# Feed-forward two tiles later behind its attention, with zero-tile matmuls in TensorE's waits

## What was changed

LAG is 4 instead of 2, so each tile's feed-forward runs two tiles later beside the attention of other tiles. The loop does tiles 9 to 12 in two trips instead of 7 to 12 in three. The lists of head and tail are new on all engines. TensorE gets matmuls of a zeroed bf16 tile in its waits in the head; they write banks that the next real matmul starts anew. Two steps on VectorE get one more wait, outside the loop, for the reader of the buffer that they write.

```diff
-LAG = 2
-FIRST_LOOP, TRIPS = 7, 3
+LAG = 4
+FIRST_LOOP, TRIPS = 9, 2
...
+        heat = sb("heat", [P, 4 * P], BF16)
...
+            pool.memset(heat[:, :], 0.0).then_inc(s_heat, 1)
...
             def norm_q_mean(n, p):
+                if isinstance(n, int):
+                    done(dve, q_xn, 1, n - 2)
...
             def x1_mean(n, p):
+                if isinstance(n, int):
+                    done(dve, b_xn, 1, n - 2)
...
+            def spin(o):
+
+                pe.wait_ge(s_heat, 1)
+                for _ in range(2):
+                    pe.matmul(o[:, :], heat[:, 0:P], heat[:, :], start=True, stop=True)
+
+            def spin_start():
+                spin(psS[0])
+
+            def spin_scores(n, g):
+                free(pe, *(((s_ex, NG, n, g - 1),) if g >= 2 else ((s_ex, NG, n - 1, g + 3),)))
+                spin(psS[g % 2])
...
             def head():          # TensorE
 
+                spin_start()
+                spin_start()
+                spin_start()
+                spin_start()
+                spin_start()
                 context_T()
                 keys_proj()
+                spin_start()
+                spin_scores(0, 0)
                 xn_T(0, 0)
                 q_proj(0, 0)
+                spin_scores(0, 0)
+                scores(0, 0, 0)
+                scores(0, 0, 1)
                 xn_T(1, 1)
                 values_in(0)
                 values_in(1)
-                scores(0, 0, 0)
-                scores(0, 0, 1)
+                scores(0, 0, 2)
+                scores(0, 0, 3)
                 q_proj(1, 1)
...
+                scores(1, 1, 2)
+                spin_scores(1, 3)
+                scores(1, 1, 3)
...
             def head():          # VectorE
 
+                rows_fill()
                 context_out()
-                rows_fill()
+                keys_bias()
+                keys_rounded()
+                keys(0)
                 norm_q_stats(0, 0)
                 norm_q_mean(0, 0)
-                keys_bias()
                 norm_q_stats(1, 1)
+                norm_q_mean(1, 1)
+                keys_rest()
                 norm_q_apply(0, 0)
-                norm_q_mean(1, 1)
-                keys_rounded()
-                keys_rest()
-                keys(0)
...
             def tail():          # TensorE, its end
...
                 x_T(14, 0)
                 gate_up(14, 0, 0)
                 gate_up(14, 0, 1)
                 gate_up(14, 0, 2)
+                down_all(12, 0)
                 x_T(15, 1)
-                down_all(12, 0)
+                hidden_T(13, 1, 0)
+                hidden_T(13, 1, 1)
                 gate_up(15, 1, 0)
                 gate_up(15, 1, 1)
                 gate_up(15, 1, 2)
-                hidden_T(13, 1, 0)
-                hidden_T(13, 1, 1)
-                down_all(13, 1)
                 hidden_T(14, 0, 0)
                 hidden_T(14, 0, 1)
+                down_all(13, 1)
                 down_all(14, 0)
```

More of the change, by code:

```diff
@@ L348, in _ @@
             run(iteration, sp)
-            for n in range(7, TILES):
+            for n in range(5, TILES):
                 store(n, n % 2)
@@ L545, in head @@
                 xn_out(5, 1)
-                weights_down(0)
+                exps(4, 0, 0)
                 probs_out(3, 1, 1)
                 probs_out(3, 1, 2)
-                x_magic(0)
-                exps(4, 0, 0)
-                exps(4, 0, 1)
+                q_rounded(5, 1)
+                exps(4, 0, 1)
+                exps(4, 0, 2)
+                att_out(3, 1)
+                probs_out(4, 0, 0)
+                exps(4, 0, 3)
+                xn_out(6, 0)
+                probs_out(4, 0, 1)
+                probs_out(4, 0, 2)
+                x_magic(0)
+                weights_down(0)
+                exps(5, 1, 0)
+                exps(5, 1, 1)
+                q_rounded(6, 0)
+                probs_out(5, 1, 0)
+                att_out(4, 0)
+                exps(5, 1, 2)
+                exps(5, 1, 3)
+                xn_out(7, 1)
                 weights_down(1)
                 weights_down(2)
+                probs_out(5, 1, 1)
+                probs_out(5, 1, 2)
+                exps(6, 0, 0)
+                exps(6, 0, 1)
                 x_hi(0, 0)
-                q_rounded(5, 1)
-                exps(4, 0, 2)
-                att_out(3, 1)
+                x_magic(1)
+                exps(6, 0, 2)
+                exps(6, 0, 3)
+                q_rounded(7, 1)
                 tanh(0, 0, 0)
                 tanh(0, 0, 1)
-                exps(4, 0, 3)
-                x_magic(1)
-                xn_out(6, 0)
+                probs_out(6, 0, 0)
+                att_out(5, 1)
                 tanh(0, 0, 2)
[L564 to L569, removed]
+                xn_out(8, 0)
+                probs_out(6, 0, 1)
+                probs_out(6, 0, 2)
+                exps(7, 1, 0)
+                exps(7, 1, 1)
                 x_hi(1, 1)
+                x_magic(2)
                 h_magic(0, 0)
-                exps(5, 1, 2)
+                exps(7, 1, 2)
+                exps(7, 1, 3)
                 tanh(1, 1, 0)
-                att_out(4, 0)
-                probs_out(5, 1, 0)
-                exps(5, 1, 3)
+                q_rounded(8, 0)
+                att_out(6, 0)
                 tanh(1, 1, 1)
+                probs_out(7, 1, 0)
                 tanh(1, 1, 2)
@@ L580, in head @@
                 h_out(0, 0, 1)
[L581 to L586, removed]
+                xn_out(9, 1)
+                exps(8, 0, 0)
+                exps(8, 0, 1)
+                probs_out(7, 1, 1)
+                probs_out(7, 1, 2)
+                q_rounded(9, 1)
+                x_hi(2, 0)
                 h_magic(1, 1)
-                exps(6, 0, 2)
-                exps(6, 0, 3)
-                x_hi(2, 0)
+                probs_out(8, 0, 0)
                 tanh(2, 0, 0)
-                att_out(5, 1)
-                q_rounded(7, 1)
-                probs_out(6, 0, 0)
+                att_out(7, 1)
+                h_out(1, 1, 0)
                 tanh(2, 0, 1)
+                h_out(1, 1, 1)
                 tanh(2, 0, 2)
-                h_out(1, 1, 0)
-                h_out(1, 1, 1)
+                exps(8, 0, 2)
+                exps(8, 0, 3)
             def iteration(i, par):
@@ L637, in tail @@
[L637 to L647, removed]
+                x_hi(7, 1)
+                h_magic(6, 0)
+                exps(13, 1, 2)
+                exps(13, 1, 3)
+                tanh(7, 1, 0)
@@ L648, in tail @@
+                q_rounded(14, 0)
+                tanh(7, 1, 1)
+                probs_out(13, 1, 0)
+                att_out(12, 0)
                 exps(14, 0, 0)
                 exps(14, 0, 1)
+                tanh(7, 1, 2)
+                x_magic(8)
+                h_out(6, 0, 0)
+                h_out(6, 0, 1)
+                exps(14, 0, 2)
+                xn_out(15, 1)
+                probs_out(13, 1, 1)
+                probs_out(13, 1, 2)
+                q_rounded(15, 1)
+                x_hi(8, 0)
@@ new lines, in tail @@
+                h_magic(7, 1)
+                exps(14, 0, 3)
+                probs_out(14, 0, 0)
+                x_magic(9)
+                tanh(8, 0, 0)
+                tanh(8, 0, 1)
+                att_out(13, 1)
+                tanh(8, 0, 2)
+                h_out(7, 1, 0)
+                h_out(7, 1, 1)
+                exps(15, 1, 0)
+                x_magic(10)
+                probs_out(14, 0, 1)
+                probs_out(14, 0, 2)
+                exps(15, 1, 1)
+                x_hi(9, 1)
@@ L650, in tail @@
+                h_magic(8, 0)
+                tanh(9, 1, 0)
+                probs_out(15, 1, 0)
+                att_out(14, 0)
+                exps(15, 1, 2)
+                exps(15, 1, 3)
+                h_out(8, 0, 0)
+                tanh(9, 1, 1)
+                tanh(9, 1, 2)
+                h_out(8, 0, 1)
+                x_magic(11)
+                probs_out(15, 1, 1)
+                probs_out(15, 1, 2)
+                h_magic(9, 1)
+                x_hi(10, 0)
                 tanh(10, 0, 0)
-                q_rounded(15, 1)
@@ L1015, in head @@
-                keys_rest()
-                keys(0)
+                weights_scale(0)
+                q_rest(0, 0)
+                norm_q_stats(2, 0)
+                norm_q_mean(2, 0)
                 norm_q_apply(1, 1)
[L1018 to L1021, removed]
                 norm_q_stats(3, 1)
+                weights_scale(1)
+                norm_q_mean(3, 1)
+                norm_q_apply(2, 0)
+                weights_add(0)
@@ L1038, in head @@
-                maxima(1, 1, 1)
+                norm_q_stats(4, 0)
+                norm_q_mean(4, 0)
+                norm_q_stats(5, 1)
+                values_mask(0)
+                weights_scale(2)
+                norm_q_apply(3, 1)
+                values_mask(1)
+                q_rest(1, 1)
```

(351 more changed lines are left out.)

505 lines of the change are left out of this document (182 added, 323 removed).

## What the kernel has to compute

```python
x = x + tanh(g_xattn) * attention(layernorm(x), ctx, ctx, Wq, bq, Wk, bk, Wv, bv, Wo, bo)
x = x + tanh(g_ffn) * ffn(layernorm(x), w_gate, w_up, w_down)

def ffn(x, w_gate, w_up, w_down):
    gate = fp4_linear(x, w_gate)
    y = fp4_linear(x, w_up)
    h = silu(gate) * y
    return fp4_linear(h, w_down)

def fp4_linear(x, w):
    return einsum('bsk,nk->bsn', fp4_quant_dequant(x), fp4_quant_dequant(w))

def fp4_quant_dequant(x):                    # blocks of 16
    scale = max(max(abs(xb)) / 6, 1e-12)
    return GRID[searchsorted(MID, abs(xb / scale))] * sign(xb / scale) * scale
```

## Baseline

| | us |
|---|---|
| median of 3 runs (lowest, highest) | 297.24 (294.55, 299.0) |
| the profiled execution | 295.46 |
| its span | 293.2 |
| TensorE matmul busy | 268.8 (92%) |
| VectorE busy | 249.7 (85%) |
| ScalarE busy | 165.5 (56%) |
| GpSimd busy | 134.2 (46%) |

### One profiled run, no edit

The page is one execution under the profiler, slowest core; times in us unless marked ns, Lnnn a source line. Parts: engine busy times, 40 slices in busy tenths (PEclk is TensorE's granted clock), DMA queues, the critical chain, the costliest instruction groups (busy, mean ns, idle before and its releaser), DMA issues.

```text
span 293.2 us, 5649 instructions
## 1 busy us (share of the span) xinstructions
PE 268.8 (92%) x1634; PEld 235.9 (80%) x1634; DVE 249.7 (85%) x713; ACT 165.5 (56%) x534; POOL 134.2 (46%) x161
## 2 busy tenths in 40 slices
PE   3599969899999999999999999999999999779866
PEld 3459859899998898989898989897988998558654
DVE  2949998999989688888888888889999998988991
ACT  1335676987777466666665656565675753322321
POOL 0844885343573345444444454547253534703700
PEclk9999797999999999999999999999999999968979
DMA  5990000000000000000000000000000000000001
GB/s 123 348 363 13 2 0 2 0 2 2 1 2 18 0 20 1 21 0 18 0 18 0 18 0 18 0 19 1 3 18 1 18 20 1 0 20 0 18 18 36
DMA packets 9052, 8.54 MB, mean 29 GB/s; under 512 B 1581, under 2 KB 8776, under 8 KB 9032
## 3 DMA queue, kind: packets, MB, share of 16 engines
q1 hardware_dynamic: 7255, 7.50, 8.1%
q10 hardware_dynamic: 1776, 0.79, 1.0%
HBM read 6.19 MB, written 2.10 MB: 28 GB/s over the span
## 4 chain that ended last, share of the span: by engine, by line
PE 45%; DVE 18%; issue 16%; POOL 15%; ACT 3%; DMA 1%; SPq 0%; POOLq 0%; DVEq 0%; ACTq 0%
PE psO L1694 8%; PE psT L1700 7%; PE psO L1686 7%; POOL ha L1473 5%; POOL hq L1476 5%; PE psO L1717 4%; DVE ha L880 3%; PE psG L1672 3%; PE psG L1673 2%; PE psG L1677 2%; PE psS L1652 2%; PE psS L1655 2%; PE psS L1658 2%; POOL ha L1484 1%; DVE wa L797 1%
## 5 line engine op out<-in xcount | busy, mean ns | idle before, releaser
L413 ACT ACTIVATE probs<-psS,negmax 128x77 f32<-128x77 f32 x256 | 60.8, 342 | 10.3 <-DVE negmax L836 10.3
L1694 PE MATMUL psO<-wdT,hT 128*128 128x256 f32 x192 | 46.6, 394 | 2.9 <-DVE X L884 2.2
L1694 PEld LDWEIGHTS psO<-wdT,hT 128*128 128x128 f32 x192 | 36.1, 196 | 9.8 <-DVE X L884 2.8
L1672 PE MATMUL psG<-wgh,xqh 128*128 128x512 f32 (+1 forms) x96 | 39.7, 413 | 3.6 <-DVE h L853 2.4
L1473 POOL TENSOR_TENSOR ha<-hc,ha 128x704 f32<-128x704 bf16 x15 | 23.7, 1583 | 33.5 <-DVE ha L880 33.5
L1686 PE MATMUL psO<-vblk,pT 128*128 128x51 f32 x320 | 38.3, 271 | 0.5 <-DVE X L884 0.5
L1686 PEld LDWEIGHTS psO<-vblk,pT 128*128 128x128 f32 x320 | 37.8, 193 | 0.9 <-DVE X L884 0.9
L1673 PE MATMUL psG<-wgl,xqh 128*128 128x512 f32 (+1 forms) x96 | 37.0, 385 | 0.0
L486 ACT ACTIVATE th<-psG 128x256 f32<-128x256 f32 (+1 forms) x48 | 17.6, 371 | 30.7 <-PE psG L1677 30.5
L440 ACT ACTIVATE pT<-psT 128x512 f32<-128x512 f32 (+1 forms) x48 | 24.5, 527 | 16.0 <-PE psT L1700 15.7
L836 DVE TENSOR_REDUCE negmax<-psS 128x4 f32<-128x308 f32 x64 | 28.6, 470 | 5.4 <-PE psS L1658 5.1
(11 more groups left out here) (117 smaller groups left out, 629.3 us busy)
## 6 DMA issues: line engine op xcount, KB each, us to landing
out_x<-X SPq DMA_DIRECT2D x16, 128.0 KB, 1.7
X<-in_x SPq DMA_DIRECT2D x2, 512.0 KB, 9.9
wraw<-in_L_ffn_w_down SPq DMA_DIRECT2D x1, 704.0 KB, 9.0
wraw<-in_L_ffn_w_gate ACTq DMA_DIRECT2D x1, 640.0 KB, 8.7
wraw<-in_L_ffn_w_up SPq DMA_DIRECT2D x1, 640.0 KB, 7.4
X<-in_x SPq DMA_DIRECT2D x4, 128.0 KB, 6.0
X<-in_x SPq DMA_DIRECT2D x2, 256.0 KB, 9.2
vblk<-in_vmask SPq DMA_DIRECT2D x2, 255.0 KB, 7.1
```

The costliest lines, as they stand in the source:

```text
L413: ins = act.activation(probs[:, p, hd * S:(hd + 1) * S], psS[g % 2][:, k * S:(k + 1) * S], ACT.Exp, bias=negmax[:, p, hd:hd + 1])
L1672: pe.matmul(o, xqh[:, p, k], wgh[:, k, at:at + w], start=(k == 0), stop=False)
L1694: return pe.matmul(psO[1][:, 0:D], hT[:, p, c * P:(c + 1) * P], wdT[:, c, :], start=(c == first), stop=(c == last))
```

## Measured

The edit cost 5.5% of the run time.

The changed kernel takes 315.66 us (median of 10 runs, 310.12 to 319.48) against 296.98 us before: the ratio is 1.0549, with an interval from 1.0436 to 1.0661. The profiled execution took 310.24 us, with a span of 308.4 us.

The account below looks back on a forecast made before the run. The prediction took TensorE to bound the kernel, busy 268.8 of 293.2 us. It summed 2.3 (zero matmuls at the start) + 3 (attention work in the head) + 2 (tail) to about 7 us won, so 290 us, range 282 to 298.

Parts of the forecast that it names:

- TensorE bounds the kernel, and the change can only win in head and tail: Whole kernel: TensorE is busy 268.8 of 293.2 us; wins come only where it idles or runs slowly, in head and tail.
- Attention work stands in the stretch where the weight preparation starved TensorE: 3 us won: Head, from 40 us: 2.0 us idle and 1.7 us of slow clock; attention work there wins 3 of these 3.7 us.
- Zero matmuls warm the start: 2.3 us, half of the possible 4.7: Head, 13.75 to 23.69 us at half pace: keeping TensorE warm could save about 4.7 us, of which half was counted.
- The tail wins 2 us: Tail, 252 to 264 us: idle gaps and a clock of 0.50; more normalizing done ahead wins 2 us.
- The way to the other side, a feed-forward tail bound by VectorE, 304 us,: Tail: about four tiles at 1.5 to 2 us above TensorE's need, ending at 304 us; slower by over 2%: chance 0.13.

## Afterwards

### Why the prediction was wrong

The prediction was 290 us, in a range of 282 to 298; the kernel took 315.66 us, and 1.0549 times the kernel before.

The main cause is the new order of the steps in the first part of the head, for whose cost the prediction's sum has no term. It leaves TensorE in waits, and the clock falls among them. Without zero matmuls in either, the kernel with the new order took 315.55 us, and with the old order put back on the four engines for that part alone, the lag of four, the loop and the tail as changed, 296.95 us (ratio 1.0141). With zero matmuls in the waits of that old order it took 289.57 us (0.9812). The new order with zero matmuls in its waits took 307.48 us (1.0498). In the profiles the scores of tile 3 end at 76.8 us after the change and 61.1 us before, 15.7 us later; all that follows takes 231.6 and 232.1 us.

- **TensorE bounds the kernel, and the change can only win in head and tail.** This held as a description. From the end of tile 3's scores to the end of the kernel it takes 229.8 to 232.1 us in five profiles (before, changed, waits filled, old order, old order with zero matmuls), whatever stands in front. What it lacked was the reverse: in the head an order can also lose.
- **Attention work stands in the stretch where the weight preparation starved TensorE: 3 us won.** This is the step that failed: the head lost 15.7 us. The step counted the work that was there to fill a wait, and not which step each engine's list has next. The lists run in order. In the new one VectorE rounds weight pieces for 4.1 us before it takes tile 1's maxima, so TensorE waits 3.55 us for the exponentials. It works out the scales of two more pieces before the remainder that frees a bank, so TensorE waits 2.67 us. Four such waits between 37 and 60 us make 8.6 us, and from 43 to 65 us the granted clock is 0.54. From the end of tile 1's scores to the end of tile 3's it took 32.1 us, against 20.5 us in the old order at full clock and 27.0 us in the new one at full clock. So about 6.5 us of these 11.6 are order and 5.1 us the clock. This split is of one profile each, and the times of the runs don't confirm it: where the waits were filled, the clock fell in an earlier stretch. Only the last two of the four waits lie in this stretch. Against the kernel before, 5.3 of the 15.7 us stood already at the end of tile 1's scores, behind the first two waits and a wait of 4.1 us for the first normalized tile, which had been 1.40.
- The Trainium skill, page "TensorE: Matmul & The Clock Gate", section "HAM oscillation — how this bites in real kernels", describes a kernel in which a wait for a DMA between groups of matmuls throttles the clock again, and the next group starts cold. The trace agrees in part: behind two waits for ScalarE, 20 value matmuls took 4.34 us that take 2.33 us at full pace, but the first scores matmul behind the 3.55 us wait took 0.38 us, against 0.82 us behind the second wait.
- **Zero matmuls warm the start: 2.3 us, half of the possible 4.7.** In this kernel they won nothing that shows: without any of them it took 315.55 us. The first query projection still took 2.05 us, behind a wait of 4.1 us (1.40 before): VectorE's new list takes the keys ahead of the first normalized tile. The mechanism was right: in the old order, with zero matmuls in later waits as well, that projection took 1.13 us. The size was about right for that order too: tile 3's scores ended at 56.0 us, 5.1 us earlier than in the kernel before. Against the old order without zero matmuls they ended 9.1 us earlier, since in that execution TensorE stayed at half pace until 39.7 us, and the median fell by 7.4 us, from 296.95 to 289.57.
- **The tail wins 2 us.** It could not be seen to win more than that. All behind tile 3's scores is 0.5 us shorter in the changed kernel, and 2.3 us shorter with the old order in front, from one profile each. The clock no longer falls in the tail, but more of the tail is bound by VectorE (9.54 of 10 us busy at 270 us, TensorE 7.35).
- **The way to the other side, a feed-forward tail bound by VectorE, 304 us,** was not the one that came: the tail cost nothing, and the head 15.7 us.
- What would have been a local mend was not one: with tile 1's maxima, the weight remainder and tile 0's values moved ahead of the steps that kept TensorE waiting, the kernel took 310.99 us, and new waits for GpSimd's weight step (1.95 us) and for the exponentials (2.02 us) stood in place of the old, while the clock from 25 to 43 us was 0.53 instead of 0.90. So the waits named above are read from the trace and not shown to carry the loss; which steps of the new order carry it stays open.

### What to carry to other kernels

Where engines run fixed lists, a new order is judged by the step that each engine has next when another waits for it, not by how much work is at hand; after a change of order, compare when the same step ends in both traces, and the difference shows in which part of the kernel the loss lies. Change the lag and the order of head and tail apart from each other: here all behind the head was 0 to 2.3 us shorter with the lag of four, and the head in its new order lost 15.7 us. What zero matmuls are worth hangs on the order that they stand in: those of the change won nothing that shows, and those put into the waits of the old order 7.4 us.

### What the runs showed of the hardware

- The granted clock in the records read 1.00 while TensorE ran at half pace at the start of the kernel: with the old order put back and no zero matmuls, the row of 25 to 43 us has a clock of 1.00, yet six transposes at 38.48 us took 1.43 us, and eight took 1.04 us at 39.75 us. The lengths of like matmuls tell the pace there.
- With the same order of matmuls the start of full pace differed by some 16 us between two executions: in the kernel before, 20 matmuls took 2.33 us from 23.51 us on, while with the old order put back behind the new lag the same 20 took 4.34 us from 23.99 us on, and the pace rose at about 39.7 us. In the second, TensorE was busy without a gap from 25 to 39.7 us at half pace. What decides it was not found.
- Zero matmuls of bf16, 128x512, took 0.43 us each at the start (10 in 4.31 us) and 0.23 us each at full pace (15 in 3.40 us).
